# Weight tiles made in pairs, and a fifth split block in each row, in a two-layer graph kernel

### What is the reference?

```python
node = h @ W1                                   # 4096 x 16
hw = jnp.einsum('nc,kcf->nkf', h, W2)
x0 = jnp.einsum('nk,nkf->nf', node, hw)
x1 = layernorm(h + relu(adj @ x0 + node @ b))   # first layer

msg = x1 @ W + B                                # second layer
sens = jnp.exp(-(1.0 / adj - 1.0) ** 2 / (2.0 * 0.5 ** 2))
weights = jnp.where(adj < 1.0, sens, 0.0)
out = layernorm(x1 + weights @ msg)
```

### Which lines change?

Weight tiles 6 to 55 lie two by two in one buffer. Their logarithm, inverse, square and last exponential each become one operation over 4096 columns; the masks stay single. The squares of pairs go in turn to VectorE and ScalarE, where five of eight tiles went to VectorE. The logarithm of a pair comes one step later for its first tile; the last exponential of a pair that ScalarE squares is put three steps behind its logarithm, next to that of the following pair. Block 4 of rows 1 to 7 is split as well.

```diff
-SPLIT = (1, 3, 5, 7)
+SPLIT = (1, 3, 4, 5, 7)
 SPLIT_FIRST = (3, 5, 7)
-DVE_SQUARED = (1, 3, 5, 6, 7)
 FIRST_STEPS = (0, 3, 5, 7, 10, 12)
-FIRST_EVEN = len(FIRST_STEPS)
-LAST_STEPS = (67, 68, 69, 71, 72, 73)
-LAST_EVEN = 64 - len(LAST_STEPS)
+FIRST_PAIR = len(FIRST_STEPS)
+LAST_STEPS = (64, 65, 67, 68, 69, 71, 72, 73)
+LAST_PAIR = 64 - len(LAST_STEPS)
...
+    groups = [m for m in range(TILES) if not in_pair(m) or m % 2 == 0]
     def exp_step(m):
...
-        return m + COL_LAG - 5 if m < LAST_EVEN else LAST_STEPS[m - LAST_EVEN]
+        return m + COL_LAG - 4 if m < LAST_PAIR else LAST_STEPS[m - LAST_PAIR]
...
     def on_dve(m):
-        if m < FIRST_EVEN or m >= LAST_EVEN:
-            return m >= LAST_EVEN
-        return m % NB in DVE_SQUARED
+        if in_pair(m):
+            return (m - FIRST_PAIR) % 4 < 2
+        return m > LAST_PAIR
...
+    for m in groups:
+        step = exp_step(m)
+        exps_at.setdefault(step, []).append(m)
+        if in_pair(m):
+            masks_at.setdefault(step - 2, []).append(m)
+            masks_at.setdefault(step - 1, []).append(m + 1)
+        else:
+            masks_at.setdefault(step - 1, []).append(m)
+        if on_dve(m):
+            dve_squares_at.setdefault(step + 1, []).append(m)
+            left_at.setdefault(step + 1, []).append(m)
+        elif in_pair(m):
+            act_squares_at.setdefault(step + 1, []).append(m)
+            left_at.setdefault(step + (3 if m + 2 < LAST_PAIR else 1), []).append(m)
+        else:
+            act_squares_at.setdefault(step, []).append(m)
+            weights_at.setdefault(step, []).append(m)
...
+        def weights(m):
+            pair = wt_pair[m % WT_RING // 2]
+            return flat(pair.rearrange("p s c n -> p (s c) n") if in_pair(m) else pair[:, m % 2, :, :])
...
-                for t in left:
-                    take_exp(t)
-                left = []
-                for t in exps_at.get(i, []):
-                    if on_dve(t):
-                        left.append(t)
-                    else:
-                        take_square(t)
-                        take_exp(t)
+                for m in left_at.get(i, []):
+                    take_exp(m)
+                for m in act_squares_at.get(i, []):
+                    take_square(m)
+                for m in weights_at.get(i, []):
+                    take_exp(m)
```

More of the change, by code:

```diff
@@ L68, in gnn_kernel, with in_pair @@
     assert D == P and xT.shape[1] == N and HALF == 2 and NB == WT_RING
+    def in_pair(m):
+        return FIRST_PAIR <= m < LAST_PAIR
+    groups = [m for m in range(TILES) if not in_pair(m) or m % 2 == 0]
+    group_of = [len([m for m in groups if m <= t]) - 1 for t in range(TILES)]
     def exp_step(m):
-        if m < FIRST_EVEN:
+        if m < FIRST_PAIR:
             return FIRST_STEPS[m]
-        return m + COL_LAG - 5 if m < LAST_EVEN else LAST_STEPS[m - LAST_EVEN]
+        return m + COL_LAG - 4 if m < LAST_PAIR else LAST_STEPS[m - LAST_PAIR]
     def is_split(i):
@@ L80, in on_dve @@
     def on_dve(m):
-        if m < FIRST_EVEN or m >= LAST_EVEN:
-            return m >= LAST_EVEN
-        return m % NB in DVE_SQUARED
+        if in_pair(m):
+            return (m - FIRST_PAIR) % 4 < 2
+        return m > LAST_PAIR
     split_tiles = [i for i in range(TILES) if is_split(i)]
-    dve_tiles = [m for m in range(TILES) if on_dve(m)]
-    act_tiles = [m for m in range(TILES) if not on_dve(m)]
+    dve_groups = [m for m in groups if on_dve(m)]
+    act_groups = [m for m in groups if not on_dve(m)]
     STEP_COUNT = TILES + COL_LAG + 1
@@ L91, in gnn_kernel @@
     exps_at = {}
-    for m in range(TILES):
-        masks_at.setdefault(exp_step(m) - 1, []).append(m)
-        exps_at.setdefault(exp_step(m), []).append(m)
+    dve_squares_at = {}
+    act_squares_at = {}
+    left_at = {}
+    weights_at = {}
+    for m in groups:
[15 more added lines that the diff above has]
+            weights_at.setdefault(step, []).append(m)
     with ExitStack() as ctx:
@@ L111, in gnn_kernel @@
         row_in = [sb(f"row_in_{s}", [P, CH, BW]) for s in range(ROW_RING)]
-        wt = [sb(f"wt_{s}", [P, CH, BW]) for s in range(WT_RING - LATE_SLOTS)]
+        wt_pair = [sb(f"wt_pair_{s}", [P, 2, CH, BW]) for s in range((WT_RING - LATE_SLOTS) // 2)]
         x_row = sb("x_row", [P, 2, BW])
@@ L136, in gnn_kernel @@
             adj_lo = [sb(f"adj_lo_{s}", [P, CH, BW], F32R) for s in range(2)]
-        wt += [sb(f"wt_{s}", [P, CH, BW]) for s in range(WT_RING - LATE_SLOTS, WT_RING)]
+        wt_pair += [sb(f"wt_pair_{s}", [P, 2, CH, BW]) for s in range((WT_RING - LATE_SLOTS) // 2, WT_RING // 2)]
+        wt = [wt_pair[s // 2][:, s % 2, :, :] for s in range(WT_RING)]
         y = sb("y", [P, BW])
@@ L371, in col_tile @@
                 at_least(pe, sum_added, t - L1_BANKS + 1)
-                pe.wait_ge(wts_made, t + 1)
+                pe.wait_ge(wts_made, group_of[t] + 1)
                 for k in range(CH):
@@ L460, in first_stage, with take_ln, take_inverse, take_square @@
                         round_x0(g - 1)
[L462 to L478, removed]
-                if on_dve(t):
-                    act.wait_ge(dve_square_made, dve_tiles.index(t) + 1)
-                    act.activation(w[:, :, :], w[:, :, :], ACT.Exp, bias=-2.0, scale=-2.0).then_inc(wts_made, 1)
-                else:
-                    act.wait_ge(act_square_made, act_tiles.index(t) + 1)
-                    act.activation(w[:, :, :], w[:, :, :], ACT.Exp, scale=-2.0).then_inc(wts_made, 1)
+            def take_ln(m):
+                w = weights(m)
+                act.wait_ge(mask_made, m + (2 if in_pair(m) else 1))
+                act.activation(w, w, ACT.Ln, bias=TINY).then_inc(ln_made, 1)
+            def take_inverse(m):
+                w = weights(m)
+                act.wait_ge(ln_made, group_of[m] + 1)
+                act.activation(w, w, ACT.Exp, scale=-1.0).then_inc(inv_made, 1)
+            def take_square(m):
+                w = weights(m)
+                act.wait_ge(inv_made, group_of[m] + 1)
+                act.activation(w, w, ACT.Square, bias=-1.0).then_inc(act_square_made, 1)
+            def take_exp(m):
+                w = weights(m)
+                if on_dve(m):
+                    act.wait_ge(dve_square_made, dve_groups.index(m) + 1)
+                    act.activation(w, w, ACT.Exp, bias=-2.0, scale=-2.0).then_inc(wts_made, 1)
+                else:
+                    act.wait_ge(act_square_made, act_groups.index(m) + 1)
+                    act.activation(w, w, ACT.Exp, scale=-2.0).then_inc(wts_made, 1)
             def square(r):
@@ L597, in mask, with take_square @@
                                          op1=ALU.mult).then_inc(mask_made, 1)
-            def take_square(t):
-                w = flat(wt[t % WT_RING][:, :, :])
-                dve.wait_ge(inv_made, t + 1)
+            def take_square(m):
+                w = weights(m)
+                dve.wait_ge(inv_made, group_of[m] + 1)
                 dve.scalar_tensor_tensor(out=w, in0=w, scalar=2.0, in1=w, op0=ALU.subtract,
@@ L687, in _ @@
                     add_row(r - 1)
-                for t in exps_at.get(i - 1, []):
-                    if on_dve(t):
-                        take_square(t)
+                for m in dve_squares_at.get(i, []):
+                    take_square(m)
                 for t in masks_at.get(i, []):
```

### What did one profiled run look like?

The page is one execution under the profiler, slowest core; times in us unless marked ns, Lnnn a source line. Parts: engine busy times, 40 slices in busy tenths (PEclk is TensorE's granted clock), DMA queues, the critical chain, the costliest instruction groups (busy, mean ns, idle before and its releaser), DMA issues.

```text
span 584.8 us, 5197 instructions
## 1 busy us (share of the span) xinstructions
PE 562.9 (96%) x1742; PEld 321.4 (55%) x1742; DVE 480.1 (82%) x539; ACT 511.8 (88%) x542; POOL 90.2 (15%) x78
## 2 busy tenths in 40 slices
PE   6999999898999999999999999999999999986996
PEld 5888888464655555555555555555555555533442
DVE  4767777997879898988988898989898989758952
ACT  3778888699987998999799979997999799889894
POOL 1799999600000000000000000000000000000000
PEclk9999999999999999999999999999999999998999
DMA  4891000598788888888878779887888874464012
GB/s 168 321 418 54 20 1 0 180 392 326 285 298 301 314 305 310 306 298 304 313 299 314 298 284 324 303 335 279 329 308 304 292 291 160 165 241 143 1 54 90
DMA packets 22986, 142.25 MB, mean 243 GB/s; under 512 B 2704, under 2 KB 2864, under 8 KB 6576
## 3 DMA queue, kind: packets, MB, share of 16 engines
q1 hardware_dynamic: 22672, 141.65, 64.8%
q10 hardware_dynamic: 288, 0.27, 0.2%
HBM read 139.81 MB, written 2.10 MB: 243 GB/s over the span
## 4 chain that ended last, share of the span: by engine, by line
PE 83%; ACT 9%; DVE 5%; issue 2%; DMA 1%; ACTq 0%; DVEq 0%
PE l_ps L374 32%; PE acc_ps L341 16%; PE hw_ps L310 5%; PE hw_ps L312 5%; PE hw_ps L311 5%; PE acc_ps L334 4%; PE acc_ps L332 4%; PE acc_ps L333 4%; ACT wt L465 2%; DVE wt L596 2%; ACT wt L470 2%; ACT wt L482 1%; ACT wt L475 1%; PE acc_ps L288 1%; DVE wt L602 1%
## 5 line engine op out<-in xcount | busy, mean ns | idle before, releaser
L374 PE MATMUL l_ps<-wt,msg 128*128 128x512 f32 x512 | 231.2, 595 | 4.4 <-DVE msg L633 4.4
L374 PEld LDWEIGHTS l_ps<-wt,msg 128*128 128x128 f32 x512 | 97.1, 191 | 117.2 <-issue 110.4
L596 DVE SCALAR_TENSOR_TENSOR wt<-wt 128x2048 f32<-128x2048 f32 x64 | 148.2, 2315 | 0.0
L465 ACT ACTIVATE wt<-wt 128x2048 f32<-128x2048 f32 x64 | 121.5, 1898 | 7.7 <-DVE wt L596 7.6
L470 ACT ACTIVATE wt<-wt 128x2048 f32<-128x2048 f32 x64 | 122.4, 1913 | 2.0
L341 PE MATMUL acc_ps<-row_in,x 128*128 128x512 f32 x264 | 118.3, 592 | 0.0
L482 ACT ACTIVATE wt<-wt 128x2048 f32<-128x2048 f32 x39 | 74.1, 1901 | 26.3 <-DVE wt L602 26.3
L602 DVE SCALAR_TENSOR_TENSOR wt<-wt 128x2048 f32<-128x2048 f32 x39 | 89.1, 2284 | 8.5 <-ACT wt L470 8.5
L452 ACT ACTIVATE prods<-hw_ps,node 128x128 f32<-128x128 f32 x256 | 73.1, 372 | 20.1 <-PE hw_ps L312 18.6
L341 PEld LDWEIGHTS acc_ps<-row_in,x 128*128 128x128 f32 x264 | 50.1, 190 | 61.6 <-issue 61.2
L569 DVE SCALAR_TENSOR_TENSOR part_acc<-hw_ps,node,part_acc 128x128 f32<-128x128 f32 x224 | 60.8, 343 | 21.1 <-PE hw_ps L312 21.1
(11 more groups left out here) (64 smaller groups left out, 382.5 us busy)
## 6 DMA issues: line engine op xcount, KB each, us to landing
row_in<-adjT_dram SPq DMA_DIRECT2D x64, 1024.0 KB, 6.7
wt<-adjT_dram SPq DMA_DIRECT2D x64, 1024.0 KB, 4.8
x_in<-xT_dram SPq DMA_DIRECT2D x8, 256.0 KB, 3.5
x_row<-xT_dram SPq DMA_DIRECT2D x8, 256.0 KB, 5.9
outT_dram<-sumT SPq DMA_DIRECT2D x8, 256.0 KB, 2.0
W_in<-W_dram SPq DMA_DIRECT2D x3, 256.0 KB, 4.7
W_in<-W_dram ACTq DMA_DIRECT2D x1, 256.0 KB, 3.7
B_sb<-B_dram SPq DMA_DIRECT2D x1, 256.0 KB, 4.9
```

Source lines behind the costliest of these rows:

```text
L374: mm = pe.matmul(l1_ps[:, t % L1_BANKS, :], msg[:, c % 2, k, :], wt[t % WT_RING][:, k, :], start=(k == 0), stop=(k == CH - 1))
L465: act.activation(w[:, :, :], w[:, :, :], ACT.Ln, bias=TINY).then_inc(ln_made, 1)
L596: dve.scalar_tensor_tensor(out=w, in0=w, scalar=1.0, in1=w, op0=ALU.is_lt, op1=ALU.mult).then_inc(mask_made, 1)
```

### What were the times without the change?

| | |
|---|---|
| median of three runs | 587.53 us (587.17 to 588.13) |
| profiled execution | 586.65 us, span 584.8 us |
| PE busy | 562.9 us (96%) |
| ACT busy | 511.8 us (88%) |
| DVE busy | 480.1 us (82%) |
| mask of one tile, DVE L596, x64 | mean 2315 ns |
| square of one tile, DVE L602, x39 | mean 2284 ns |
| square of one tile, ACT L475, x25 | mean 1902 ns |
| logarithm of one tile, ACT L465, x64 | mean 1898 ns |
| subtraction of a split, DVE L589, x31 | mean 2292 ns |

### Faster or slower?

Run time went up by 0.59%.

The changed kernel takes 590.70 us (590.26 to 591.47) where the kernel before, timed beside it, takes 587.77 us (587.17 to 588.13): a ratio of 1.0059, 95% interval 1.0046 to 1.0071 (the quotient of these two medians is 1.0050). It is slower by some 3 us. The profiled execution's span is 588.5 us against 584.8 us.

What follows compares the result with a forecast made beforehand. TensorE was taken to bound the kernel from the first column tile to the last row's end, then the weights. -4.8 + 0.5 + 4.8 = +0.5, less a little for cheaper pairs, gave 587.3 us, range 584.3 to 589.8.

Steps and rivals of the forecast that it cites:

- TensorE bounds the rows: From the first column tile to the last row's end, only fewer TensorE cycles shorten the time; busy all 40 us of a late stretch.
- a fifth split block takes 0.68 us off a row: In rows with a fifth split block, a column tile plus row tile takes 6.19 us split, 6.87 us unsplit.
- VectorE and ScalarE keep up in the rows: In a 55 us row, VectorE adds a 3.5 us split and drops a 2.3 us square; ScalarE needs 50 us or less.
- almost nothing: ScalarE's spare time in a late 40 us stretch, its long queue only just in time; VectorE had 4.1 us to spare.
- the weights give the gain back once the row tiles end: After the row tiles, ScalarE's weight queue ends at 521.8 instead of 517.0, 4.8 us late, giving back what TensorE won.
- -4.8 us for seven split blocks: In seven rows, each fifth split block saves TensorE 0.68 us, 4.8 us in all.
- +0.5 for VectorE in the second row: In the second row, the extra split may hold VectorE up by 0.5 us.
- +4.8 for the end: After the row tiles, ScalarE's queue from the square of tiles 50 and 51 ends 4.8 us late on the old clock.
- cheaper pairs: Pair operations were expected to save some fixed cost, none on TensorE's path; the sum took off a little for this.
- The forecast of no change: For the whole kernel, a time of 587.3 us; the chance of staying within 0.2% was 0.36.
- The way named for the other side: VectorE's in-order 4.4 us squares delay masks and splits; TensorE waits about 0.5 us per row, near 591 us; slower 0.28.

### Why was the prediction wrong?

**The main cause.** The weight tiles made two by two (the pairs) leave ScalarE late where they end. From the end of VectorE's square of tiles 50 and 51 it has 36.0 us of work without a gap, and the last row's layer norm stands behind it in program order; from the start of VectorE's square at this step to that norm's square the kernel before needed 35.07 us, the changed one 40.47 us. With the pairs alone the kernel takes 592.84 us against 586.87 us, with the fifth split alone 583.86 us, and with one operation of that queue, a square of 3.6 us, moved to VectorE the changed kernel falls from 1.0059 to 1.0012 of the time before. The loss is ScalarE's lateness at the end of the pairs, about 5.4 us, and it is larger than what the fifth split wins.

**What held.** That TensorE bounds the rows and that a fifth split block takes 0.68 us off a row: a row took 55.05 us instead of 55.72. That VectorE and ScalarE keep up in the rows: TensorE was busy for 55.00 of 55 us in the changed kernel, and also with the fifth split put into the kernel before, where VectorE has five single squares and five splits in a row and is busy for 53.38 us. ScalarE had more room than the prediction gave it: "almost nothing" was read from a stretch of 40 us with 39.68 us of work, and over 55 us of a row the kernel before has 51.15. That the weights give the gain back once the row tiles end, through ScalarE's queue counted from the square of tiles 50 and 51: forecast 36.1 us of ScalarE's work, measured 36.0.

**Where it failed: the terms of the sum.** The forecast was -4.8 us for seven split blocks, +0.5 for VectorE in the second row and +4.8 for the end, +0.5 in all, or 588.0 us on the 587.53 before. The 587.3 that it gave takes off 0.7 us more for cheaper pairs, without a reason: the 3.6 us of a pair operation were in the term of the end already, and in the rows no pair lies on TensorE's path.

- This is the step that failed by most: the gain was counted as seven blocks. ScalarE's queue hangs on VectorE's square of tiles 50 and 51, and the chain of waits that leads to this square leaves TensorE at 471.87 us. The last row's fifth split block, row tile 60, runs from 478.1 us and shortens nothing any more; so the fifth split brought the norm's square 3.4 us earlier without pairs, but 2.5 us with them. In the second row nothing was won: its extra split made the first column tile come 0.9 us later (with that one split left out the tile came 53.96 us instead of 54.89 us behind the first stage), or 0.1 us in the one trace with it where TensorE's clock did not fall there. The five rows between gave 5 x 0.67 = 3.35 us, and since the first column tile had come at 157.61 instead of 156.83 us, 2.6 us had arrived when the queue began, where the forecast had 4.8 - 0.5 = 4.3.
- The end was counted too low by 0.6 us: it cost 5.4 us. The prediction had VectorE's square start at 481.3 us on the time scale of the kernel before and end at 485.7; there the square of that step starts at 481.95 us, so a square of 4.4 us ends at 486.4 (measured: 483.8, and 2.6 us had been won).
- A term was missing. The eight matmuls behind the wait for the last messages took 6.00 us instead of 5.14 us, 0.9 us, at a lower granted clock (0.54 instead of 0.71 over their first 5 us).

So -2.6 + 5.4 + 0.9 = +3.7 us in the traces, and about 3 us in the times. The forecast of no change came from two large terms that nearly cancelled, and both were off to the same side, the gain by most (1.7 us).

**The way named for the other side** was that VectorE's long squares would make TensorE wait half a microsecond in each row, to 591 us. The time came out there, but not so: from 170 to 495 us, in five rows and more, TensorE was busy all the time.

**Operations of double width.** A pair operation of ScalarE takes 3.61 us and two single ones 2 x 1.90 us, so each pair saves about 0.19 us; on VectorE a pair's square takes 4.42 us and two single ones 2 x 2.28. The Trainium skill, "VectorE: DVE Perf Modes", section on the TRN2 errata, says that VectorE and ScalarE operations that read SBUF pay a fixed extra cost per instruction, not a constant factor; the trace agrees. The saving is real and bought nothing: in the rows ScalarE isn't the limit, and as it also takes the squares of four of eight tiles now, where it took three, its work in a row fell only from 51.86 to 51.56 us.

### What carries over to other kernels?

Here larger operations on an engine with idle time changed when its results came and made no row faster. In such a change look at the place where the pattern ends, and count from the last wait of that engine how much work lies in its queue before the next thing others need (here the norm's square, behind twelve operations). Moving the end of the pattern didn't remove that queue: with the pairs ended three rows earlier it still cost 2.6 us. And when a forecast is the difference of two large terms, find the event on which the second hangs, since only what is won before that event counts.

### What was not expected of the hardware?

TensorE's granted clock in the first row differs between traces of the same instructions. Windows of the kernel before and of the changed one, whose first row tiles are the same:

```profile
116.00:121.00 5.00, 4.24 (x16) 3.05 (x17) 4.97 (x5) 4.32 (x4) 0.00 (x0) 1.00 0.93 347
```

```profile
116.00:121.00 5.00, 5.00 (x14) 3.66 (x14) 4.97 (x5) 4.34 (x3) 0.00 (x0) 0.66 0.97 333
```

After a wait of 2.14 us for VectorE in both, the granted clock stays at 1.00 in one and is 0.66 on average in the other: there the short matmuls of the first split tile follow each other at 0.43 us, the lower level of 1.2 GHz, and then at 0.23 us, 2.4 GHz, and the tile takes 4.57 us instead of 2.84. Five of the seven traces of this study have the drop. With the pairs alone, whose start is otherwise that of the kernel before, the clock fell, and the first column tile came 53.97 us behind the first stage instead of 53.14 us. The Trainium skill, "TensorE: Matmul & The Clock Gate", part 1, says that how much runs at the lower clock varies from run to run of one kernel; the runs agree. Of fifteen executions of the kernel before, timed beside the experiments, four had a mean granted clock of 0.990 and the others 0.993 to 0.995. The drop came in the five traces whose first stage ended at 102.3 to 103.1 us and in neither of the two where it ended at 103.7 us or later; whether the one causes the other was not tried.

The eight matmuls behind the last wait for messages (4.41 us in both traces) took 5.14 us before, 6.00 us after and 5.41 to 6.42 us in the other traces, with the same instructions; part of every small difference at the end is that. It may not be mere scatter: the three traces that have the whole 36.0 us queue behind the last row have 6.00 to 6.42 us, and a granted clock of 0.50 to 0.54 over the first 5 us, the other four 5.14 to 5.41 us and 0.66 to 0.71. So part of this time may belong to the cost of the pairs; whether TensorE's longer waits ahead of them bring the clock down was not tried.
